# Weights sent with the image chunks, rates in a transfer of their own, and a merged recurrence at the front of a vision layer

### What does this kernel compute?

```python
h = einsum('bnk,dk->bnd', patches(x), W) + b
# taps of the state space layer, one set per channel d
A  = (-diag(exp(L_param)) + P_left @ P_right) * exp(log_dt)
dA = solve(I - A / 2, I + A / 2);  dB = solve(I - A / 2, B * exp(log_dt))
k[t] = C . (dA^t dB)
h = h + causal_conv(layernorm(h), k) + D * layernorm(h)
h = h + ffn(layernorm(h))      # three gelu / top-k stages
```

### Which lines change?

The rates (L_param and log_dt) get a small transfer of their own; the other parameters go through ScalarE's queue. Each third of the embedding's weights travels with the chunk of x that it multiplies. ScalarE multiplies P_left and B by dt in one instruction. VectorE does products that share a factor in one instruction (three vectors by ig, two rows by ig, state and adjoint by a_diag), and the loop's last step advances the state instead of the adjoint. TensorE has 4 warming products in place of 12, opens the convolution's bank ahead of the embedding, does the second pair's token transposes and the pattern product earlier, and splits the taps at 5 instead of 7. ScalarE does the second pair's squares ahead of the first pair's transposed copy and of tap 2's diagonal.

```diff
-C_L, C_PL, C_PR, C_B, C_C = 0, STATE, 3 * STATE, 5 * STATE, 6 * STATE
-C_D, C_DT = 7 * STATE, 7 * STATE + 1
-C_TB = C_DT + 1
-SSM_COLS = 7 * STATE + 3
-FIRST_TAPS = 7
+C_PL, C_B, C_PR, C_C = 0, 2 * STATE, 3 * STATE, 5 * STATE
+C_D, C_TB = 6 * STATE, 6 * STATE + 1
+SSM_COLS = 6 * STATE + 2
+FIRST_TAPS = 5
 LAST_TAP = TAPS - 1
-WARM = 12
+WARM = 4
...
+        plb = par[:, C_PL:C_PL + 3 * STATE].rearrange("p (i n) -> p i n", i=3)
+        xu, bi = xub[:, 0:2, :], xub[:, 2, :]
+        a_diag, yv = ayv[:, 0, :], ayv[:, 1:3, :]
+
+        def each(row, n):
+
+            return row.unsqueeze(1).to_broadcast([P, n, STATE])
...
-            sp.dma_start(par[:, :], ssm).then_inc(s_par, 16)
-            sp.dma_start(wt[:, :, :], w_t).then_inc(s_w, 16)
-            for c in range(2 * XG):
-                sp.dma_start(xt[:, c, :, :], x_t[c]).then_inc(s_x[c], 16)
+            sp.dma_start(par_rate[:, :], rate).then_inc(s_rate, 16)
+            for c in range(XG):
+                sp.dma_start(wx[:, c, :, :], wx_t[c]).then_inc(s_x[c], 16)
+            for c in range(XG):
+                sp.dma_start(xt[:, c, :, :], x_t[c]).then_inc(s_x[XG + c], 16)
...
+            act.dma_start(par[:, :], ssm).then_inc(s_par, 16)
+            act.wait_ge(s_rate, 16)
+            A.activation(edt[:, :], par_rate[:, 0:STATE], ACT.Exp, bias=par_rate[:, STATE:]).then_inc(s_exp, 1)
+            A.activation(dt[:, :], par_rate[:, STATE:], ACT.Exp).then_inc(s_exp, 1)
             act.wait_ge(s_par, 16)
-            A.activation(edt[:, :], par[:, C_L:C_L + STATE], ACT.Exp, bias=par[:, C_DT:C_DT + 1]).then_inc(s_exp, 1)
-            A.activation(dt[:, :], par[:, C_DT:C_DT + 1], ACT.Exp).then_inc(s_exp, 1)
+            act.wait_ge(s_exp, 2)
+            A.activation(scaled[:, :, :], plb, ACT.Copy, scale=dt[:, 0:1]).then_inc(s_exp, 1)
...
             embedded(1)
             normed(0)
+            squares(1)
+            normed_t(0)
             tap_diagonal(2)
-            normed_t(0)
-            squares(1)
             tap_diagonal(3)
+            normed(1)
             tap_diagonal(4)
-            normed(1)
-            tap_diagonal(5)
             normed_t(1)
-            for k in range(6, LAST_TAP):
+            for k in range(5, LAST_TAP):
...
-            dve.wait_ge(s_par, 16)
             dve.wait_ge(s_exp, 1)
             n = step(V.tensor_scalar(g_plus[:, :], edt[:, :], 0.5, 1.0, ALU.mult, ALU.add))
             step(V.tensor_scalar(g_minus[:, :], edt[:, :], -0.5, 1.0, ALU.mult, ALU.add))
             after_step(n)
             n = step(V.reciprocal(ig[:, :], g_plus[:, :]))
-            dve.wait_ge(s_exp, 2)
+            dve.wait_ge(s_par, 16)
+            dve.wait_ge(s_exp, 3)
             after_step(n)
-            for i in range(2):
-                n = step(V.scalar_tensor_tensor(out=xu[:, i, :], in0=pl[:, i, :], scalar=dt[:, 0:1], in1=ig[:, :],
-                                                op0=ALU.mult, op1=ALU.mult))
-            m = step(V.scalar_tensor_tensor(out=bi[:, :], in0=par[:, C_B:C_B + STATE], scalar=dt[:, 0:1],
-                                            in1=ig[:, :], op0=ALU.mult, op1=ALU.mult))
-            step(V.tensor_tensor(a_diag[:, :], g_minus[:, :], ig[:, :], ALU.mult))
+            n = step(V.tensor_tensor(xub[:, :, :], scaled[:, :, :], each(ig[:, :], 3), ALU.mult))
+            a_diag_at = step(V.tensor_tensor(a_diag, g_minus[:, :], ig[:, :], ALU.mult))
             after_step(n)
             for i in range(2):
                 for j in range(2):
                     n = step(dot(vx[:, 2 * i + j:2 * i + j + 1], vr[:, i, :], xu[:, j, :], 2 * i + j))
-            after_step(m)
             for i in range(2):
-                step(dot(half_bdot[:, i:i + 1], vr[:, i, :], bi[:, :], 4 + i, 0.5))
+                step(dot(half_bdot[:, i:i + 1], vr[:, i, :], bi, 4 + i, 0.5))
...
-            step(V.tensor_tensor(yv[:, 0, :], vr[:, 0, :], ig[:, :], ALU.mult))
+            yv_at = step(V.tensor_tensor(yv, vr, each(ig[:, :], 2), ALU.mult))
...
-            step(V.tensor_tensor(yv[:, 1, :], vr[:, 1, :], ig[:, :], ALU.mult))
+            after_step(a_diag_at)
+            step(V.tensor_tensor(decayed[:, 1, :], a_diag, c_row, ALU.mult))
             after_step(n)
             n = step(V.tensor_scalar(xf[:, :, :], xr[:, :, :], det[:, 2:3], 2.0, ALU.mult, ALU.mult))
-            step(V.tensor_tensor(decayed_y[:, :], a_diag[:, :], c_row, ALU.mult))
-            after_step(n)
-            n = step(V.scalar_tensor_tensor(out=half_x[:, :], in0=xf[:, 0, :], scalar=half_bdot[:, 0:1],
-                                            in1=bi[:, :], op0=ALU.mult, op1=ALU.add))
 
             def dots(out_, m, v, j):
                 for i in range(2):
                     n = step(dot(out_[:, i:i + 1], m[:, i, :], v, j + i))
                 return n
 
-            dots(udot, xf, c_row, 2)
             after_step(n)
-            state = step(V.scalar_tensor_tensor(out=states[:, 0, :], in0=xf[:, 1, :], scalar=half_bdot[:, 1:2],
+            n = step(V.scalar_tensor_tensor(out=half_x[:, :], in0=xf[:, 0, :], scalar=half_bdot[:, 0:1],
+                                            in1=bi, op0=ALU.mult, op1=ALU.add))
+            step(dot(udot[:, 0:1], xf[:, 0, :], c_row, 2))
+            after_step(n)
+            state = step(V.scalar_tensor_tensor(out=chains[:, 0, 0, :], in0=xf[:, 1, :], scalar=half_bdot[:, 1:2],
                                                 in1=half_x[:, :], op0=ALU.mult, op1=ALU.add))
+            step(dot(udot[:, 1:2], xf[:, 1, :], c_row, 3))
+            after_step(yv_at)
 
             def tap(k, left_, right_, j):
-                dot(taps[:, k:k + 1], left_, right_, j).then_inc(s_tap, 1)
+                return dot(taps[:, k:k + 1], left_, right_, j).then_inc(s_tap, 1)
 
             adjoint_at = 0
             for k in range(HALF):
-                more_x = k < HALF - 1
-                now, turned = states[:, k, :], adjoint[:, k, :]
-                if more_x:
-                    after_step(state)
-                    dots(wdot, yv, now, 0)
-                    done_x = step(V.tensor_tensor(decayed_x[:, :], a_diag[:, :], now, ALU.mult))
+                now, turned = chains[:, k, 0, :], (chains[:, k, 1, :] if k else c_row)
+                more_y = k < HALF - 1
+                after_step(state)
+                dots(wdot, yv, now, 0)
+                if k == 0:
+                    decayed_at = step(V.tensor_tensor(decayed[:, 0, :], a_diag, now, ALU.mult))
+                    tap(0, turned, now, 5)
+                elif more_y:
+                    after_step(adjoint_at)
+                    decayed_at = step(V.tensor_tensor(decayed[:, :, :], chains[:, k, :, :], each(a_diag, 2), ALU.mult))
+                    dots(udot, xf, turned, 2)
+                else:
+                    decayed_at = step(V.tensor_tensor(decayed[:, 0, :], a_diag, now, ALU.mult))
+                    after_step(adjoint_at)
+                    tap(2 * k - 1, turned, chains[:, k - 1, 0, :], 4)
+                done = steps[0]
+                after_step(decayed_at)
+                done_x = step(V.scalar_tensor_tensor(out=half_x[:, :], in0=xf[:, 0, :], scalar=wdot[:, 0:1],
+                                                     in1=decayed[:, 0, :], op0=ALU.mult, op1=ALU.add))
+                if k and more_y:
+                    tap(2 * k - 1, turned, chains[:, k - 1, 0, :], 4)
+                if more_y:
+                    after_step(done)
+                    done_y = step(V.scalar_tensor_tensor(out=half_y[:, :], in0=yv[:, 0, :], scalar=udot[:, 0:1],
+                                                         in1=decayed[:, 1, :], op0=ALU.mult, op1=ALU.add))
                 if k:
-                    after_step(adjoint_at)
-                    dots(udot, xf, turned, 2)
-                    step(V.tensor_tensor(decayed_y[:, :], a_diag[:, :], turned, ALU.mult))
-                done_y = steps[0]
-                if more_x:
-                    after_step(done_x)
-                    done_x = step(V.scalar_tensor_tensor(out=half_x[:, :], in0=xf[:, 0, :], scalar=wdot[:, 0:1],
-                                                         in1=decayed_x[:, :], op0=ALU.mult, op1=ALU.add))
-                if k:
-                    tap(2 * k - 1, turned, states[:, k - 1, :], 4)
-                after_step(done_y)
-                done_y = step(V.scalar_tensor_tensor(out=half_y[:, :], in0=yv[:, 0, :], scalar=udot[:, 0:1],
-                                                     in1=decayed_y[:, :], op0=ALU.mult, op1=ALU.add))
-                tap(2 * k, turned if k else c_row, now, 5)
-                if more_x:
-                    after_step(done_x)
-                    state = step(V.scalar_tensor_tensor(out=states[:, k + 1, :], in0=xf[:, 1, :], scalar=wdot[:, 1:2],
-                                                        in1=half_x[:, :], op0=ALU.mult, op1=ALU.add))
-                after_step(done_y)
```

(73 more changed lines are left out.)

### Where does the old version spend its time?

How to read it: one execution, slowest core, us unless ns; L and a number is a source line. 1 busy time by engine, 2 the same in 40 slices (tenths; PEclk the granted TensorE clock), 3 DMA queues, 4 the chain that set the end, 5 groups by cost and what they waited for, 6 DMA issues and landing times.

```text
span 80.7 us, 1520 instructions
## 1 busy us (share of the span) xinstructions
PE 64.8 (80%) x364; PEld 50.5 (63%) x364; DVE 67.4 (84%) x438; ACT 48.1 (60%) x135; POOL 23.2 (29%) x93
## 2 busy tenths in 40 slices
PE   5999997989998999536693949379999999199850
PEld 5988873489984277425482649354446599198740
DVE  0199999999978799969998988699999999989520
ACT  6350287784360789976449547999668984620410
POOL 7910031400001747490047651700013145200000
PEclk9999999999999999999999999999999999999998
DMA  1899990000000000000000000000000000000211
GB/s 21 313 350 372 415 233 8 0 0 8 0 0 0 0 4 4 4 0 0 0 0 0 0 0 8 4 0 0 0 0 0 0 0 0 0 4 0 73 33 33
DMA packets 2249, 3.80 MB, mean 47 GB/s; under 512 B 256, under 2 KB 896, under 8 KB 2240
## 3 DMA queue, kind: packets, MB, share of 16 engines
q1 hardware_dynamic: 2240, 3.71, 13.8%
HBM read 3.44 MB, written 0.26 MB: 46 GB/s over the span
## 4 chain that ended last, share of the span: by engine, by line
PE 35%; ACT 31%; DVE 11%; POOL 7%; issue 7%; DMA 3%; POOLq 1%; DVEq 0%
ACT sign_out L563 11%; PE ps_q L1271 10%; PE ps_c L1219 9%; PE ps_z L1295 4%; DMA par<-ssm 3%; ACT g L593 3%; PE ps_c L1313 3%; ACT rt L568 3%; PE ps_q L1313 3%; PE ps_h L1167 2%; ACT e L578 2%; DVE junk L707 2%; POOL rstd L385 2%; ACT g L573 2%; ACT L578 2%
## 5 line engine op out<-in xcount | busy, mean ns | idle before, releaser
L1167 PE MATMUL ps_h<-warm 128*128 128x128 f32 x136 | 19.6, 299 | 1.9 <-POOL warm L355 1.0
L1167 PEld LDWEIGHTS ps_h<-warm 128*128 128x128 f32 x136 | 18.1, 210 | 4.5 <-issue 2.3
L874 DVE MAX8 cand<-below 128x8 f32<-128x32 f32 (+3 forms) x76 | 14.7, 218 | 0.0
L1271 PE MATMUL ps_q<-piwt,rt 128*128 128x256 f32 x32 | 8.0, 392 | 4.6 <-ACT rt L568 4.6
L1271 PEld LDWEIGHTS ps_q<-piwt,rt 128*128 128x128 f32 x32 | 5.8, 189 | 6.2 <-ACT rt L568 5.5
L1219 PE MATMUL ps_c<-xn_t,tap_diag 128*128 128x256 f32 (+11 forms) x46 | 8.6, 336 | 0.0
L1219 PEld LDWEIGHTS ps_c<-xn_t,tap_diag 128*128 128x128 f32 x46 | 7.6, 189 | 0.8 <-ACT xn_t L523 0.2
L502 ACT ACTIVATE tap_diag<-ident,taps 128x128 f32<-128x128 f32 x14 | 5.1, 398 | 3.3 <-DVE junk L707 3.3
L861 DVE SCALAR_TENSOR_TENSOR below<-g,ranked 128x512 f32<-128x512 f32 x8 | 6.0, 746 | 1.0 <-POOL ranked L429 0.8
L913 DVE SCALAR_TENSOR_TENSOR r<-g,thr 128x512 f32<-128x512 f32 (+1 forms) x9 | 6.1, 683 | 0.2 <-DVE pick_a L895 0.2
L406 POOL TENSOR_SCALAR coef<-rates,gsum 128x5 f32<-128x5 f32 x6 | 2.8, 470 | 9.2 <-ACT g L593 8.9
(11 more groups left out here) (179 smaller groups left out, 154.2 us busy)
## 6 DMA issues: line engine op xcount, KB each, us to landing
xt<-x_t SPq DMA_DIRECT2D x6, 256.0 KB, 4.6
piwt<-piw_t SPq DMA_DIRECT2D x1, 512.0 KB, 6.8
wt<-w_t SPq DMA_DIRECT2D x1, 384.0 KB, 3.5
ipt<-ip_t SPq DMA_DIRECT2D x1, 256.0 KB, 5.3
ops<-op SPq DMA_DIRECT2D x1, 256.0 KB, 6.7
par<-ssm SPq DMA_DIRECT2D x1, 225.5 KB, 2.5
oiwt<-oiw_t SPq DMA_DIRECT2D x1, 128.0 KB, 6.5
out<-o_sb SPq DMA_DIRECT2D x1, 128.0 KB, 1.8
```

The source lines that it names most:

```text
L874: chain[s, t] = step(V.max(out=cands[s][:, t, 8 * q:8 * q + 8], in_=src))
L1167: last = T.matmul(ps_h[:, 0:P], warm[:, 0:P], warm[:, 0:P], start=True, stop=True)
L1271: last = T.matmul(ps_q[t % 2][:, 0:N_PROC], rt[:, t % 2, c * P:(c + 1) * P], piwt[:, c, :], start=(c == 0), stop=(c == N_IN // P - 1))
```

### How fast was the old version?

| what | value |
|---|---|
| time, median of 3 | 82.51 us (82.49 to 84.26) |
| profiled execution | 82.57 us, span 80.7 us |
| busy PE / DVE / ACT / POOL | 64.8 / 67.4 / 48.1 / 23.2 us |
| granted TensorE clock, mean | 0.995 |
| par<-ssm, 225.5 KB | 2.5 us from issue to landing |
| wt<-w_t, 384.0 KB | 3.5 us |
| xt<-x_t, 6 chunks of 256.0 KB | 4.6 us, median |
| out<-o_sb, 64.0 KB | 1.6 us |
| data moved, second to fifth slice of 2.0 us | 313, 350, 372, 415 GB/s |

### What did the forecast say?

Two paths, VectorE's recurrence and ScalarE's normalisation with TensorE's products, were taken to bound the convolution's end; about 1.6 us saved on the recurrence and faster products gave 1.9 us, so 80.6 us, range 79.8 to 81.8 us.

### Faster or slower?

The kernel now needs 2.2% more time.

The kernel became slower: 84.5 us, median of 4 runs (84.32 to 84.62), against 82.9 us before (82.49 to 84.26, 4 runs). The ratio is 1.022, with a 95% interval of 1.017 to 1.028: a loss, of which the interval does not say whether it is more than 2%. The profiled execution took 84.44 us with a span of 82.6 us; before it was 82.57 us with 80.7 us.

What follows compares the result with a forecast made beforehand.

Steps and rivals of the forecast that it cites:

- its first one: Convolution's end, 24.3 us into the span: everything behind hangs on it untouched, so a gain there passes through to the end.
- The small transfer: Start of VectorE's recurrence: rates (33 KB) land about 0.8 us sooner; as scaling needs parameters and a ScalarE pass, 0.6 us counted.
- The guess from the 64 KB stores: Parameter load at the start: rates should land about 0.8 us sooner, as the 64 KB stores land in 1.6 us.
- Merging products and reordering the head of the recurrence: VectorE's recurrence: one scaling product for three saves 0.35 us, seven merged pairs 0.4 us, reordered head dependences 0.2 us.
- The normalisation: ScalarE's path, behind tap 0 at 9.97 us: tap 0 moves ahead of two operations, so it starts about 1.8 us sooner.
- TensorE's dense run of products: Convolution's 7.35 us of back-to-back products: normalisation 1.8 us sooner, plus 0.3 us from reordered squares, opening and pattern products.
- this path: Second path to the convolution's end: ScalarE's normalisation decides when TensorE may begin its 7.35 us of products.
- 1.9 us was forecast: Convolution's end: TensorE's products end half a microsecond behind the last diagonal, near 22.4 us, 1.9 us gained.
- the forecast 1.6 us: VectorE's recurrence: its savings sum to about 1.6 us, so the last diagonal begins at 21.9 us instead of 23.54 us.
- The danger that was named: Embedding or convolution: with 8 warming products fewer, TensorE runs at first-pass pace, costing 2.4 us, time 83.0 us.

### Why was the prediction wrong?

The main cause of the measured outcome is TensorE's last branch. It jumps over code that these data never run, and took 3.64 us instead of 0.43 us, because the 16 KB piece of code that holds its target had not been fetched when it came. The change took ten products out of TensorE's program, 364 passes down to 344, and with them the fetch that used to come shortly before. When only the never-executed code behind the branch was made shorter, the changed kernel took 81.24 us instead of 84.5 us, and the branch 0.35 us; when only that code was made longer in the old kernel, it took 85.75 us at best instead of 82.6 us, and the branch 3.55 us. With ten products put back into TensorE's idle time later in the changed kernel, a fetch came ahead of the branch again and the branch took 0.43 us. This agrees with the Trainium skill, page "Runtime: NRT & Kernel Launch", section "Instruction fetch mechanics", which says that a taken branch whose target is not in the window of two pages forces a fetch before execution can go on. The runs give the price, 3.1 to 3.3 us; in the changed kernel's trace the fetch that came while the branch stood took 1.3 us of it, and what the rest went into stays open. The page "Advanced Engine Details and Errata" of the Trainium skill, section "Control Flow Timing", puts a compare-and-branch at about 108 ns; here TensorE's took 347 ns at the least, and the measurement decides.

The step of the prediction that failed is its first one: "everything behind it hangs on that end and is untouched, so a gain there should pass through to the end". The gain did pass through to the last computation, which began 1.31 us sooner, 76.64 us instead of 77.95 us. But what lies behind was not untouched: its instructions were the same, their place in the program was not.

The rest of the forecast, point by point:

- The small transfer was to start the recurrence 0.6 us sooner. It gave nothing: the 32.5 KB of rates landed 2.4 us after their issue, where 225.5 KB had taken 2.5 us, and the first product of the recurrence began at 4.63 us instead of 4.64 us. The guess from the 64 KB stores at the end of the kernel (1.6 us) did not hold beside the large chunks that follow at once; which of queueing and size made it so was not isolated.
- Merging products and reordering the head of the recurrence was to save 0.95 us. It saved 1.02 us: from the recurrence's first product to its last diagonal 17.88 us instead of 18.90 us. This term was right.
- The normalisation was to start 1.8 us sooner and TensorE's dense run of products 2.1 us sooner. The norm's first squares began at 10.43 us instead of 10.61 us, and the dense run at 16.92 us instead of 16.96 us. The embedding ended later, at 9.05 us instead of 8.66 us, since the second of the three chunks that carry its weights and x landed only at 6.92 us, a wait for which the forecast had no term. In its new order TensorE then transposed the second half's tokens ahead of the first half's normalised ones, and waited for the second half's bias, which ScalarE began at 12.16 us. The dense run is shorter, 6.36 us against 7.35 us, as two products fell away and three more were done ahead of it. But in both kernels it ended 0.77 us after VectorE's last diagonal began (24.31 - 23.54 and 23.28 - 22.51 us), and its last product needs that diagonal: by these times VectorE's recurrence set the end, so the missing 2.1 us on this path did not show.
- Together the convolution ended 1.03 us sooner, where 1.9 us was forecast, as the recurrence gained 1.03 us and not the forecast 1.6 us; another 0.28 us came behind it, most of it before 34 us, and its cause was not followed. With the 1.31 us alone the time would have been about 81.3 us (82.57 - 1.31), inside the predicted range of 79.8 to 81.8 us, which is what the changed kernel with the shorter fallback took.
- The danger that was named, TensorE at the pace of its first passes with fewer warming products, did show: the embedding's first four passes took 0.51 us each, the next eight 0.26 us. It cost nothing on the chain of waits, since TensorE then still waited 0.37 us for the second chunk to land. The granted clock stood at 1.00 from 24 us to the last computation, so it does not explain the slower time. It fell to half only when TensorE's products were over (1.00 from 77 to 78.6 us, 0.52 from 78.6 to 82.6 us), and with two warming products put back into the changed kernel the branch took 3.69 us at a clock that was full for its first 2.8 us.

### What carries over to other kernels?

When a kernel ends in a branch over a long fallback, the length of that engine's program, executed or not, can belong to its timing (shown here for TensorE): look at the duration of the branch and at the instruction fetches just ahead of it, before and after a change. A loss that appears behind the last computation is not explained by the stage that was edited; compare the waits at the program's end first. Cutting most of TensorE's fallback kept the gain of 1.3 us here, but such a kernel no longer has a complete fallback; shortening it by a loop or by moving code was not tried.

### What did the runs show of the hardware that had not been expected?

- Code that is never executed changed the time by 3.2 to 3.3 us in both directions: 84.5 to 81.24 us when it was made shorter, 82.6 to 85.75 us when it was made longer.
- The granted clock can fall in the middle of a kernel after a gap that does no harm elsewhere. With ten warming products added in the pattern layer, the clock fell to 0.50 behind a stretch (50 to 52 us) in which TensorE was busy for 0.29 us; so it went by the times in three of four executions (88.2 us), and in the fourth the clock held (81.5 us). The changed kernel without these products had the same gap, and its clock held:

```profile
50.00:52.00 2.00, 0.31 (x3) 0.31 (x4) 1.22 (x7) 1.99 (x5) 1.13 (x4) 1.00 0.02 4
52.00:54.00 2.00, 2.00 (x16) 1.51 (x14) 1.99 (x17) 1.97 (x5) 0.00 (x0) 1.00 0.00 0
```

  More work on TensorE ahead of the gap did not protect it, and the loss of 6.7 us is larger than anything that the change was about. As executions of one kernel differ in this, the gap alone does not decide it; what does was not settled.
